# Two looked-up columns in the first gather pass, and edge activations divided between two passes

### What does this kernel compute?

```python
# block 1: h = relu(layernorm(x)); four-head attention and a two-hop mean
e = leaky_relu((hh[src] * a_src).sum(-1) + (hh[dst] * a_dst).sum(-1))   # hh = h @ W_att
local = segment_sum(segment_softmax(e, dst) * hh[src], dst).mean(heads)
glob = two times: h = segment_sum(h[src], dst) / degree
x = x + concat(local, glob @ W_g + b_g) @ W_w + b_w
# block 2: five layers on relu(layernorm(x))
for l in range(5):
    h = leaky(x @ W1[l] + b1[l]) @ W2[l] + b2[l]
    e = leaky(edge_attr @ We1[l] + be1[l]) @ We2[l] + be2[l]
    agg = segment_sum(h[src] * e * dot_scale[l], dst)
    x = layernorm(x + agg * res_w[l]) * ln_g[l] + ln_b[l]
```

### Which lines change?

In the first pass GpSimd gathers six of eight columns (`K - K1`), and TensorE looks up the other two by one-hot products with the table in three bf16 parts. The inner halves of layers 0 and 1 (`LH`) stay in the first pass; those of layers 2 to 4 move to the second, which loads the attributes again. Each attribute load, 127 partitions and one, is issued as 112, 15 and one. PSUM banks for the halves go from four to three. Buffers are moved to make room.

```diff
-ACT_RING = 5
+LH = 2
+K1 = 2
...
+        def found1(c):
+            return psum[:, 3 + 3 * (c % 2), 0:K1 * 3 * W1R].rearrange("p (m n) -> p m n", n=3 * W1R)
+        def halves(g):
+            return (g + 1) * LH if g < CH else CH * LH + (g - CH + 1) * (L - LH)
+        def nth(g, i):
+            return halves(g - 1) + i
+        def pass_of(g):
+            return (0, g, attr_nat, attr_c, act_ring1, e1_hop, 0, LH) if g < CH else \
+                (1, g - CH, attr2_nat, attr2_c, act_ring2, e1_gat, LH, L - LH)
...
+            def store_acts(g):
+                _, c, _, _, ring, _, l0, layers = pass_of(g)
+                for i in range(layers):
+                    sp.wait_ge(ya_sb, nth(g, i) + 1)
+                    sp.dma_start(acts[l0 + i, c, :, :], ring[:, i, :]).then_inc(act_out[l0 + i], 16)
...
-                sp.dma_start(to[0:P - 1, :, :], most).then_inc(nat_in[b], 16)
+                for lo, hi in ((0, P - 16), (P - 16, P - 1)):
+                    sp.dma_start(to[lo:hi, :, :], most[lo:hi, :, :]).then_inc(nat_in[b], 16)
...
             for c in range(CH):
+                if c % 2 == 0 and c + 4 <= CH:
+                    load_cols1((c + 4) // 2)
                 if c + 2 < CH:
                     load_nat(c + 2)
-                if c:
-                    store_acts(c - 1)
+                store_acts(c)
                 sp.wait_ge(hop_steps, (c + 1) * K)
...
             for c in range(CH):
+                if c + 2 < CH:
+                    load_nat(CH + c + 2)
+                store_acts(CH + c)
                 sp.wait_ge(gat_steps, (c + 3) * K)
                 sp.dma_start(chunk_rows(rows2, c, WG), run2[:, c % 2, :, :]).then_inc(rows2_out[c % 2], 16)
...
-                gather_chunk(c, c % SL, table1, gather1, g1_ready, K)
+                gather_chunk(c, c % SL, table1, gather1, g1_ready, K - K1)
...
+            def leaked(g):
+                _, c, _, _, ring, _, l0, layers = pass_of(g)
+                for i in range(layers):
+                    act.wait_ge(ya_ps, nth(g, i) + 1)
                     if c:
-                        act.wait_ge(act_out[l], 16 * c)
+                        act.wait_ge(act_out[l0 + i], 16 * c)
                         settle()
+                    nc.scalar.activation(ring[:, i, :], psum[:, nth(g, i) % 3, :], ACT.Identity,
+                                         bias=be_leak[:, l0 + i:l0 + i + 1], scale=LEAK).then_inc(ya_z, 1)
...
             def messages(c, s, n):
+                if c + 1 < CH:
+                    copy_attr(CH + c + 1)
+                leaked(CH + c)
                 act.wait_ge(g2_ready[s], n * (16 * K))
                 act.wait_ge(gat_steps, (c + 1) * K)
...
+            def first_halves(g):
+                _, _, _, of, _, e1, _, layers = pass_of(g)
+                pe.wait_ge(at_sb, g + 1)
                 settle()
-                for l in range(L):
-                    i = c * L + l
-                    if i >= 4:
-                        pe.wait_ge(ya_sb, i - 3)
+                for i in range(layers):
+                    n = nth(g, i)
+                    if n >= 3:
+                        pe.wait_ge(ya_sb, n - 2)
                         settle()
...
+            def look_up1(c):
+                pe.wait_ge(hot1_done, c // 2 + 1)
+                if c >= 2:
+                    pe.wait_ge(sum1_done, c - 1)
+                settle()
+                for m in range(K1):
+                    at = (c % 2 * K1 + m) * P
+                    for j in range(NJ):
+                        ins = mm(found1(c)[:, m, :], hot1[c // 2 % 2 * NJ + j][:, at:at + P],
+                                 parts1[:, j, :, :].rearrange("q a w -> q (a w)"), start=(j == 0), stop=(j == NJ - 1))
+                ins.then_inc(found1_ps, 1)
...
             for c in range(CH):
-                transpose_attr(c)
-                if c:
-                    first_halves(c - 1)
+                if c + 1 < CH:
+                    transpose_attr(c + 1)
+                first_halves(c)
+                if c + 1 < CH:
+                    look_up1(c + 1)
                 degrees(c, c % SL)
...
+            for c in range(CH):
+                if c + 1 < CH:
+                    transpose_attr(CH + c + 1)
+                first_halves(CH + c)
...
+            def hop_chunk(c):
+                s = c % SL
+                dve.wait_ge(found1_ps, c + 1)
                 if c >= SL:
+                    dve.wait_ge(es_done, c - SL + 1)
                     dve.wait_ge(rows1_out[s], 16 * (c // SL))
+                nc.vector.tensor_reduce(gather1[:, s, K - K1:, :], found1(c).rearrange("p m (a w) -> p m w a", a=3), AX.X, ALU.add)\
+                    .then_inc(sum1_done, 1)
+                dve.wait_ge(g1_ready[s], 16 * (K - K1) * (c // SL + 1))
...
-                    if c and 2 <= k < 2 + L:
-                        leaky_edges(c - 1, k - 2)
+                    if k == K - K1 - 1:
+                        dve.wait_ge(sum1_done, c + 1)
+                    if 2 <= k < 2 + LH:
+                        leaky_edges(c, k - 2)
+                    elif (c + 3) // 2 < (CH + 1) // 2:
+                        at = (1 - c % 2) * (K - LH) + k - (LH if k >= 2 + LH else 0)
+                        one_hot1((c + 3) // 2, NJ * at // (2 * (K - LH)), NJ * (at + 1) // (2 * (K - LH)))
...
+            for g in range(NG):
+                of, to, left = t1[:, grp(g), :], parts1[:, grp(g), :, :], Steps(dve, left_steps, g * 3)
+                left.then(nc.vector.tensor_copy(to[:, :, 0, :], of))
+                left.then(tt(left1[:, :, :], of, to[:, :, 0, :], ALU.subtract))
+                left.then(nc.vector.tensor_copy(to[:, :, 1, :], left1[:, :, :]))
+                tt(to[:, :, 2, :], left1[:, :, :], to[:, :, 1, :], ALU.subtract).then_inc(parts1_ready, 1)
...
                     prev = run2[:, s % 2, k, :]
+                    if 1 <= k < 1 + L - LH:
+                        leaky_edges(CH + c, k - 1)
                     if n1 is not None and k >= ON_ACT:
```

More of the change, by code:

```diff
@@ L168, in build @@
         gatherg = gring[:, 0:SL * K * F].rearrange("p (s k w) -> p s k w", s=SL, k=K)
+        by_lane = sb("by_lane", [P, 2 * K * F])
+        mask_x = sb("mask_x", [P, 2, F, K])
+        x_nodes = sb("x_nodes", [NQ, 2 * NJ * F])
+        agg = sb("agg", [NQ, NJ, F])
+        cen = sb("cen", [NQ, 2, GJ, F])
         stage = arena[:, NJ * WG:]
@@ L177, in build @@
         from_right = gring[:, 0:T * H].rearrange("p (t h) -> p t h", h=H)
-        act_out_ring = stage[:, after:after + ACT_RING * 4 * P].rearrange("p (r n) -> p r n", r=ACT_RING)
+        act_ring1 = stage[:, after:after + LH * 4 * P].rearrange("p (r n) -> p r n", r=LH)
+        act_ring2 = union[:, 0:(L - LH) * 4 * P].rearrange("p (r n) -> p r n", r=L - LH)
         be_leak = sb("be_leak", [P, L])
         e1_at = after + T * H
-        e1 = stage[:, e1_at:e1_at + L * CE1].rearrange("p (l c) -> p l c", l=L)
-        assert ACT_RING * 4 * P <= T * H and e1_at + L * CE1 <= 4 * K * WG - WG
+        e1_hop = stage[:, e1_at:e1_at + LH * CE1].rearrange("p (l c) -> p l c", l=LH)
+        e1_gat = mask_x[:, :, :, :].rearrange("p b f k -> p (b f k)")[:, 0:(L - LH) * CE1].rearrange("p (l c) -> p l c", l=L - LH)
+        attr2_nat = by_lane[:, 0:4 * P].rearrange("p (b d) -> p b d", b=2)
+        attr2_c = by_lane[:, 4 * P:8 * P].rearrange("p (b d) -> p b d", b=2)
+        parts1 = x_nodes[:, 0:NJ * 3 * W1R // 2].bitcast(BF16).rearrange("q (j a w) -> q j a w", j=NJ, a=3)
+        left1 = cen[:, :, :, :].rearrange("q b k f -> q (b k f)")[:, 0:GJ * W1R].rearrange("q (k w) -> q k w", w=W1R)
+        wide1 = 2 * K1 * P // 2
+        src_row1 = dst_f[0:NQ, 0:2 * wide1].bitcast(F16).rearrange("q (b n) -> q b n", b=2)
+        hot1 = []
+        for tile, lo, hi in ((arena[0:NQ, :], 0, T * H), (arena[0:NQ, :], T * H + T, NJ * (WG + W1R)),
+                             (agg[:, :, :].rearrange("q j f -> q (j f)"), 0, NJ * F),
+                             (cross_flat[0:NQ, :], 8 * P, NJ * NQ), (x_nodes, NJ * 3 * W1R // 2, 2 * NJ * F)):
+            lo = -(-lo // 8) * 8
+            hot1 += [tile[:, at:at + wide1].bitcast(BF16) for at in range(lo, hi - wide1 + 1, wide1)]
+        assert len(hot1) >= 2 * NJ
         used = [HOT - NJ * WG]
@@ L294, in build @@
         be_leak_set, ya_z = sem("be_leak_set"), sem("ya_z")
+        hot1_done, found1_ps, sum1_done, parts1_ready, left_steps = (sem(n) for n in (
+            "hot1_done", "found1_ps", "sum1_done", "parts1_ready", "left_steps"))
+        src1_in = [sem(f"src1_in{b}") for b in range(2)]
         rowsg_out = [sem(f"rowsg_out{s}") for s in range(SL)]
@@ L401, in _ @@
                 sp.dma_start(lnp[:, :, 2 * F + 1], res_w.partition_broadcast(NQ)).then_inc(weights_in, 16)
-            sp.wait_ge(e1_zero, 1)
+            sp.wait_ge(e1_zero, 2)
             with nc.allow_non_contiguous_dma(reason="bias vectors"):
[L405 to L409, removed]
@@ L411, in store_acts @@
-            def store_acts(c):
```

(149 more changed lines are left out.)

28 lines of the change are left out of this document (3 added, 25 removed).

### Where does the old version spend its time?

One profiled execution on the slowest core, in us unless ns is written; L12 is line 12 of the kernel. 1 busy time (PEld: TensorE's weight loads), 2 busy tenths in 40 slices (PEclk: granted clock), 3 DMA queues, 4 the chain that ended last, 5 costly groups with the idle time before them and its releaser, 6 DMA issues.

```text
span 8615.3 us, 109813 instructions
## 1 busy us (share of the span) xinstructions
PE 5339.3 (62%) x40560; PEld 4577.8 (53%) x40560; DVE 4915.4 (57%) x12125; ACT 1768.6 (21%) x3661; POOL 4795.4 (56%) x4625
## 2 busy tenths in 40 slices
PE   4666664000004677776777767777767777678776
PEld 3555553000003666665676666666656666566665
DVE  3444445545543566665666656666656666566665
ACT  1222222344443111111111111111111111111111
POOL 5555555777773555554555545555455555455554
PEclk8666666555555778886887877888878878688887
DMA  3444443445543222221222222222222222222322
GB/s 111 151 153 154 150 151 111 144 158 170 169 160 98 59 75 78 74 74 52 74 77 71 78 57 69 76 75 74 73 55 76 75 74 74 53 77 74 81 74 56
DMA packets 492309, 814.23 MB, mean 95 GB/s; under 512 B 117400, under 2 KB 197904, under 8 KB 478720
## 3 DMA queue, kind: packets, MB, share of 16 engines
q1 hardware_dynamic: 339936, 625.27, 21.3%
q0 software_dynamic: 151840, 181.94, 10.5%
HBM read 372.16 MB, written 434.48 MB: 94 GB/s over the span
## 4 chain that ended last, share of the span: by engine, by line
PE 51%; issue 20%; another core or an unknown queue 10%; DVE 8%; POOL 7%; ACT 2%; DMA 1%; SPq 0%; ACTq 0%; POOLq 0%; DVEq 0%
PE psum L1049 35%; PE psum L1066 7%; PE psum L907 5%; POOL gring L557 4%; POOL agg L564 2%; DVE arena L1323 2%; DVE arena L1384 2%; PE psum L1061 2%; ACT arena L677 1%; PE psum L882 1%; DVE by_lane L1445 1%; DVE gring L1428 1%; DVE arena L1186 1%; DVE arena L1307 1%
## 5 line engine op out<-in xcount | busy, mean ns | idle before, releaser
L557 POOL DMA_INDIRECT gring<-tableh,src_i x2778 | 2932.0, 1055 | 2589.9 <-DVE gring L1428 1560.0
L1049 PE MATMUL psum<-penalty,arena 125*128 125x192 bf16 x25240 | 2856.9, 266 | 832.6 <-issue 796.9
L1049 PEld LDWEIGHTS psum<-penalty,arena 125*128 125x128 bf16 x25240 | 2352.3, 106 | 1151.2 <-issue 1104.4
L557 POOL DMA_INDIRECT gring<-table,src_i x1616 | 1594.1, 986 | 920.8 <-issue 473.2
L1384 DVE TENSOR_SCALAR arena<-dst_f,node_id 125x640 bf16<-125x640 f16 x5060 | 1684.7, 386 | 0.0
L774 ACT COPY run<-by_lane 128x512 f32<-128x512 f32 x505 | 570.1, 1129 | 4671.8 <-DVE by_lane L1445 3751.1
L1422 DVE TENSOR_REDUCE gring<-psum 128x128 f32<-128x384 f32 x505 | 330.0, 653 | 1994.4 <-PE psum L1049 1163.4
L907 PE MATMUL psum<-cross,arena 128*128 128x256 f32 x2020 | 687.7, 502 | 441.2 <-DVE arena L1186 262.8
L907 PEld LDWEIGHTS psum<-cross,arena 128*128 128x128 f32 x2020 | 491.6, 255 | 605.6 <-issue 521.1
L1186 DVE SCALAR_TENSOR_TENSOR arena<-psum,arena 128x512 f32<-128x512 f32 x505 | 377.6, 748 | 731.4 <-ACT arena L677 551.1
L968 PE MATMUL psum<-arena,cross 128*125 128x324 f32 x50 | 22.7, 622 | 1226.7 <-DVE arena L1323 1215.9
(11 more groups left out here) (217 smaller groups left out, 3865.4 us busy)
## 6 DMA issues: line engine op xcount, KB each, us to landing
rows<-arena SPq DMA_DIRECT2D x101, 1296.0 KB
acts<-arena SPq DMA_DIRECT2D x505, 256.0 KB
arena<-acts SPq DMA_DIRECT2D x505, 256.0 KB
rowsg<-run SPq DMA_DIRECT2D x505, 256.0 KB
gring<-tableh,src_i POOLq DMA_INDIRECT x2778
gring<-table,src_i POOLq DMA_INDIRECT x1616
rows<-run SPq DMA_DIRECT2D x101, 256.0 KB
dst_f<-pe_src SPq DMA_DIRECT2D x253, 93.8 KB
```

What stands on the lines that cost most here:

```text
L557: pool.indirect_dma_start(ring[:, s, k, :], None, table, bass.IndirectOffsetOnAxis(ap=src_i[:, c * K + k:c * K + k + 1], axis=0))\
L1049: ins = mm(found(n)[:, m, :], hot_at(n // 2, j)[:, at:at + P], parts[:, j, :, :].rearrange("q a f -> q (a f)"), start=(j == 0), stop=(j == ...
```

### How long did it take before?

| what | value |
| --- | --- |
| median of three runs | 8637.32 us (8621.3 to 8643.04) |
| profiled execution, its time | 8617.11 us |
| its span | 8615.3 us |
| busy: PE, DVE, ACT, POOL | 5339.3, 4915.4, 1768.6, 4795.4 us |
| granted TensorE clock, 800 to 1200 us (first pass) | 0.69 |
| granted TensorE clock, 1800 to 2000 us (second pass) | 0.50 |
| granted TensorE clock, 3000 to 4000 us (layers) | 0.78 |
| degree products, line 882, 800 to 1200 us | 248 in 56.0 us busy |
| transposes of attributes, line 893, 800 to 1200 us | 62 in 16.7 us busy |

### What did the forecast say?

TensorE was taken to limit the first pass, a loop through ScalarE's moved activations the second. The sum was 8637 - 60 + 280 + 10 = about 8867 us; predicted 8865 us, range 8620 to 9060.

### What happened to the run time?

The kernel now needs 0.53% more time.

The kernel after takes 8673.20 us (median of 26 runs, 8619.98 to 8722.45) where the kernel before takes 8630.34 us (26 runs, 8581.45 to 8683.62) beside it: a ratio of 1.0053, 95% interval 1.0035 to 1.0070. It is slower by 43 us, a fifth of the 235 us that were forecast. The profiled execution took 8663.49 us, its span is 8661.7 us.

What follows compares the result with a forecast made beforehand.

Steps and rivals of the forecast that it cites:

- The moved activations close a loop in the second pass: Second pass: three activations ahead of ScalarE's messages wait for the previous chunk's store; about 14 us a chunk, +280 us.
- Sums, leaky steps and hand-over: Second-pass loop, VectorE: four running sums and three leaky steps, 4.5 us, plus about 0.5 us of hand-over.
- Messages and copy: Second-pass loop, ScalarE: sixteen messages of 0.27 us and a copy, 5.0 us a chunk.
- The store: Second-pass loop: store after VectorE's third leaky step, which ScalarE's activations wait for; 2.5 to 4 us by estimate.
- 0.9 MB of added transfers share the queue.: Added transfers of 0.9 MB a chunk share the queue with the row stores; no time was given.
- TensorE becomes the limit of the first pass: First pass: TensorE needs 12.4 us a chunk instead of 13.0, 0.6 less, times 101 chunks: -60 us.
- the look-up was priced at 145 ns a product: First pass, TensorE: 50 look-up products a chunk at 145 ns with issue gaps, 7.3 us at 192 columns.
- the saved gathers: First pass, GpSimd: six gathers take about 7.4 us a chunk instead of 9.8, no longer near the limit.
- 10 were forecast: At the start: splitting the table into three parts adds some 10 us.
- The layers were counted as equal: The five later layers, most of the run, keep their code and were counted as unchanged.

### Why was the prediction right in direction and wrong in size?

The change made the kernel slower by 43 us (8673.2 beside 8630.3) because a gain and a loss of nearly the same size cancel: in the two traces the first pass became 118 us shorter and the second 139 us longer, 19 us were added at the start, and the rest (+6) lies within the scatter of parts that did not change. The main cause of the loss is that ScalarE's three moved activations stand ahead of the messages (its sixteen weightings of a chunk), so that each chunk of the second pass waits for the last chunk's activations; with them behind the messages 75 of the 139 us went. The forecast was 235 us slower; it had the sign of each term right and both large sizes wrong, the second pass by 141 us and the first by 58.

- "The moved activations close a loop in the second pass, about 14 us a chunk, +280 us." The loop is there and runs as forecast: running sums, third leaky step, its store, one more activation, messages and copy. Its steps take 12.39 us in the median, and four chunks of five take 12.2 to 13.1 us, where the kernel before takes 5.8 to 24. With the three activations placed behind the messages, same work and same transfers, that even beat was gone and the second pass fell from 1276 to 1201 us. The step of the prediction that failed is the size of this term: 1276.5 / 101 = 12.6 us a chunk, +139 us. Sums, leaky steps and hand-over were put at 5.0 us and took 4.06, since in the trace these steps of VectorE overlap by about 0.1 us and no hand-over came on top. Messages and copy were put at 5.0 and took 4.5. The store was an estimate of 2.5 to 4 us from no row; with the release of ScalarE it took 3.21 in the median, near its middle. The rise was also rounded up: 14 less the 11.35 us of a chunk before is 2.65, not 2.8, which makes 15 us in all.
- The forecast has no term for TensorE in the second pass. The twelve products of a chunk that the moved inner halves need take some 5 us there, and in part of the chunks they, and not the store, are the last thing that the third activation waits for (11.4% of the chain between 1800 and 2200 us, the stores 10.3%).
- "0.9 MB of added transfers share the queue." Named, with no price. Of the 139 us, the order on ScalarE holds 75; the other 64 stayed when the order was turned, and also when two sets of activation buffers took away the wait for the last chunk's store (second pass 1218 us). The transfers are one candidate, the added work of ScalarE and VectorE another; that part of the cause stays open.
- "TensorE becomes the limit of the first pass, 12.4 us a chunk, -60 us." In the kernel after, TensorE's lines and its issue do fill the chain. The chunk took 11.8 us in the stretch that was read, and the pass became 118 us shorter. This term too was mis-sized: the look-up was priced at 145 ns a product, from stages at a granted clock near 0.78; here it took 122 ns, at 0.85, and the remaining half products 322 instead of 345 ns.
- What the forecast did not ask is which half of the change shortens the first pass. Its account rests on the saved gathers and on TensorE's products. Without the look-up, with all eight columns gathered and the rest of the change in place, the first pass took 1237 us in the one trace there is, as in the traces with the look-up (1207 to 1242). So the gain does not need the look-up: it comes with the rest of the change. The three moved activations, which also cause the loss, are the largest part of that rest; that they alone earn the gain was not run. That the sign of this term was right is therefore partly luck. The look-up costs 19 us of preparation (10 were forecast) and returns at most 30 in these traces. What holds the pass at 12.2 us a chunk without it is open.
- The split of the loads was left out of the sum. Put alone into the kernel before, it showed no effect (ratio 1.0026, 0.9993 to 1.0059; first pass 1321 us). With the loads of the changed kernel put back to 127 partitions the time was 8959 us in one run: second pass 1530 us, 253 more, with TensorE's transposes waiting for the load. It is the condition under which the move costs only 139 us.
- The layers were counted as equal. They took 5790 and 5810 us; another kernel that holds the whole change took 5560 us where one without it took 5618 on the same chip. No effect is shown.

### What carries over to other kernels?

Work moved into a stage whose engine has time is not free: look for the place where it stands in that engine's program, since there its waits are put ahead of what the next engine needs; here the same activations cost 75 us less behind the messages than ahead of them. A closed loop shows itself in an even beat: look at how much the time from chunk to chunk varies, and not only at its mean. When two parts of a change are meant to work together, price each alone: the part that looked like the purpose (two gathers less) carried little of the gain in these traces. And price a stage at the clock that it will have, not at the one of the stage from which a row is taken.

### What did the runs show of the hardware?

A load in 127 partitions runs its packets one after another: in the trace of the kernel before, the 128 packets of 1 KB of one chunk's load start over 6.0 us (median), 46 ns each; issued as 112, 15 and 1 partitions, they start over 2.0 us in the first pass of the kernel after and over 1.0 us in its second. That fits the Trainium skill, "DMA: Bandwidth & Descriptors", section "Why a DMA increments its semaphore by 16 and not by 1": a transfer uses the largest number of engines up to 16 that divides the slowest dimension of its source and of its destination, and 127 partitions leave one. What came as a surprise is where this is paid. The next issue on the same queue is held in both passes, for 2.85 us in the first (0.25 with the split) and for 5.26 us in the second (1.12). In the first pass this cost nothing that stands out of the scatter. In the second, where row stores of 1.3 MB a chunk go through the same queue and TensorE waits for the load, it cost 253 us.

In the first pass the granted clock was 0.56 without the look-up, 0.69 in the kernel before and 0.85 in the kernel after, with TensorE busy for 181, 270 and 327 us of 400. Busy time alone does not set it: in the second pass of the kernel after it was 0.66 at 173 us of 400. These values are means over TensorE's two levels, 1.2 and 2.4 GHz. The added look-up made the products beside it faster: a half product took 426 ns without it and 322 ns with it.

One chip ran the same program 3.2% faster than another (8323.71 and 8600.65 us, medians of 19 runs each). The second pass was equal on both (1134 and 1131 us), in traces of the kernel before with other buffer addresses on the one and with the split load on the other; the layers differed by about 160 us (5618 and 5775). Whole times were compared only beside each other on one chip.
